# Two attention blocks on one core: the transposed maxima go to another bank and another place in TensorE's order, and some maximum steps are grouped in pairs

### Which function is being tuned?

```python
# layer 0                                     # T = 1024 positions, 8 heads of 64
x = _group_norm(hidden_states, gn_gamma, gn_beta).reshape(B, C, T).transpose(0, 2, 1)
q, k, v = x @ wq.T + bq, x @ wk.T + bk, x @ wv.T + bv          # split in 8 heads
scores = jnp.einsum('bhid,bhjd->bhij', q * scale, k)
probs = jax.nn.softmax(scores, axis=-1)
ctx = jnp.einsum('bhij,bhjd->bhid', probs, v)
out = _layer_norm(ctx @ wo.T + bo, ln_gamma, ln_beta)
return out.transpose(0, 2, 1).reshape(B, C, H, W) + residual
# layer 1: group norm, q k v by one qkv_w, the same softmax attention,
#          proj_w @ attn + proj_b + x, and no layer norm
```

### What does the change do?

The transposed maxima of units 1 to 7 are written to the first bank of `max_ps` and no longer to `work_ps`. For the maxima of units 1 to 6 the transposes stand right behind the projection of queries in step 3, ahead of the two value steps; where there is no such projection (unit 7's maxima) they stay at the end of the step. TensorE's first maximum step of units 2 to 7 now waits until ScalarE has copied the transposed maxima of the unit before. Between images of the second layer, the maximum steps come two at a time behind every second output tile; the odd one of each pair is written to the two banks that held `acc_ps` and `work_ps`, now one tile. ScalarE's program keeps its order.

```diff
-        acc_ps = psum("acc_ps", [P, HALF])
-        work_ps = psum("work_ps", [P, HALF])
+        acc_work = psum("acc_work", [P, 2, HALF])
+        acc_ps, work_ps = acc_work[:, 0, :], acc_work[:, 1, :]
...
+        def rows_ps(u):
+            return max_ps[:, 0, :] if u else acc_ps[:, :]
+        def max_place(u, m, pairs):
+            return acc_work if pairs and u == 0 and m % 2 else max_ps
...
-            def max_step(i, u, m):
+            def max_step(i, u, m, pairs=False):
...
+                if m == 0 and u > 1:
+                    pe.wait_ge(m_done.sem, m_done.at(i, u))
...
-                pe.wait_ge(max_done.sem, max_done.at(i, MAXES * u + m))
+                pe.wait_ge(max_done.sem, max_done.at(i, MAXES * u + max(m - pairs, 0)))
+                if pairs and m == 1:
+                    pe.wait_ge(ctx_raw.sem, ctx_raw.at(i, 0))
+                    pe.wait_ge(l_taken.sem, l_taken.at(i, 0))
                 for head in range(2):
-                    mm = pe.matmul(max_ps[:, head, :], q_high[OWN[head], u % 2, columns_of(it)],
+                    mm = pe.matmul(max_place(u, m, pairs)[:, head, :], q_high[OWN[head], u % 2, columns_of(it)],
...
             def max_rows(i, u):
                 pe.wait_ge(max_both.sem, max_both.at(i, u + 1))
-                if u:
-                    fill_work((m_done, m_done.at(i, u + 1)))
-                else:
+                if u == 0:
                     pe.wait_ge(ctx_raw.sem, ctx_raw.at(i, 0))
...
                         if s == Q_STEP and u + 2 < UNITS:
                             q_tile(i, layer, u + 2)
+                            max_rows(i, u + 1)
...
-                        if s == STEPS - 1 and not last:
+                        if s == STEPS - 1 and u == UNITS - 2:
                             max_rows(i, u + 1)
...
                     if more:
-                        max_step(i + 1, 0, n)
+                        if layer == 0:
+                            max_step(i + 1, 0, n)
+                        elif n % 2 == 0:
+                            max_step(i + 1, 0, n, pairs=True)
+                            max_step(i + 1, 0, n + 1, pairs=True)
                         if n in V_BEHIND:
                             v_tile(i + 1, following, V_BEHIND[n])
```

More of the change, by code:

```diff
@@ L453, in max_rows @@
                 pe.wait_ge(max_both.sem, max_both.at(i, u + 1))
-                if u:
-                    fill_work((m_done, m_done.at(i, u + 1)))
-                else:
+                if u == 0:
                     pe.wait_ge(ctx_raw.sem, ctx_raw.at(i, 0))
-                rows = work_ps if u else acc_ps
                 for it in range(QUERY_TILES):
-                    mm = pe.transpose(rows[0:D + 1, columns_of(it)], neg_max[:, it, :], identity)
+                    mm = pe.transpose(rows_ps(u)[0:D + 1, columns_of(it)], neg_max[:, it, :], identity)
                 mm.then_inc(mt_acc.sem, 1)
@@ L657, in take_max @@
                 act.wait_ge(s_acc.sem, s_acc.at(i, max(KT * (u - 1), 0)))
-                nc.scalar.activation(m_rows[0:D + 1, u % 2, :], (work_ps if u else acc_ps)[0:D + 1, :], ACT.Copy).then_inc(m_done.sem, 1)
+                nc.scalar.activation(m_rows[0:D + 1, u % 2, :], rows_ps(u)[0:D + 1, :], ACT.Copy).then_inc(m_done.sem, 1)
             def exp_step(i, u, jt):
@@ L702, in body @@
                             take_sum(i, u - 1)
-                        if s == Q_STEP and u + 2 < UNITS:
-                            split_q(i, layer, u + 2)
                         if s == STEPS - 1 and u + 1 < UNITS:
+                            if u + 2 < UNITS:
+                                split_q(i, layer, u + 2)
                             take_max(i, u + 1)
@@ L828, in take_v, with row_max @@
                     .then_inc(v_done.sem, 1)
-            def row_max(i, u, m):
+            def row_max(i, u, m, pairs=False):
                 half, it = m // QUERY_TILES, m % QUERY_TILES
@@ L834, in row_max @@
                     dve.wait_ge(max_both.sem, max_both.at(i, u))
-                nc.vector.tensor_reduce(half_max[:, half, it, :], max_ps[:, :, :], AX_X, ALU.max, negate=True)\
+                nc.vector.tensor_reduce(half_max[:, half, it, :], max_place(u, m, pairs)[:, :, :], AX_X, ALU.max, negate=True)\
                     .then_inc(max_done.sem, 1)
@@ L942, in body @@
                     if more and n < MAXES:
-                        row_max(i + 1, 0, n)
+                        if layer == 0:
+                            row_max(i + 1, 0, n)
+                        elif n % 2 == 0:
+                            row_max(i + 1, 0, n, pairs=True)
+                            row_max(i + 1, 0, n + 1, pairs=True)
                         if n == MAXES - 1:
```

### What did one profiled run look like?

One profiled execution on the slowest core, in us unless ns is written; L12 is line 12 of the kernel. 1 busy time (PEld: TensorE's weight loads), 2 busy tenths in 40 slices (PEclk: granted clock), 3 DMA queues, 4 the chain that ended last, 5 costly groups with the idle time before them and its releaser, 6 DMA issues.

```text
span 4169.5 us, 60606 instructions
## 1 busy us (share of the span) xinstructions
PE 4097.9 (98%) x21312; PEld 2332.6 (56%) x21312; DVE 2472.8 (59%) x3102; ACT 1640.1 (39%) x2069; POOL 2410.6 (58%) x1162
## 2 busy tenths in 40 slices
PE   8999999999999999998999999999999999999999
PEld 5555555555555555555555555555555555555554
DVE  5665666666666566665666556465564656546454
ACT  3434534345343452434434335243352424424243
POOL 3746737467374673745737548375683746737365
PEclk9999999999999999999999999999999999999999
DMA  2011010110101101011110010101001010010101
GB/s 83 21 32 40 21 51 21 32 40 21 51 21 33 39 21 51 21 31 56 35 59 26 31 41 21 51 21 41 31 21 51 21 56 26 16 51 16 51 1 36
DMA packets 108695, 144.82 MB, mean 35 GB/s; under 512 B 6848, under 2 KB 72512, under 8 KB 108224
## 3 DMA queue, kind: packets, MB, share of 16 engines
q1 hardware_dynamic: 108480, 141.51, 10.8%
HBM read 107.93 MB, written 33.55 MB: 34 GB/s over the span
## 4 chain that ended last, share of the span: by engine, by line
PE 91%; DVE 3%; ACT 2%; issue 1%; DMA 1%; POOL 1%; ACTq 0%; SPq 0%; DVEq 0%; POOLq 0%
PE acc_ps L507 21%; PE scores_ps L478 15%; PE work_ps L393 14%; PE scores_ps L534 11%; PE max_ps L448 8%; PE scores_ps L435 8%; PE scores_ps L485 5%; PE scores_ps L393 3%; PE work_ps L515 3%; PE work_ps L460 2%; DVE xn L802 1%; DVE half_max L835 1%; ACT x_in L638 1%; ACT e L668 1%; DMA x_res<-in_x 1%
## 5 line engine op out<-in xcount | busy, mean ns | idle before, releaser
L1030 POOL TENSOR_TENSOR e_sum<-e_sum,e 128x1024 f32<-128x1024 f32 x768 | 1869.4, 2434 | 355.2 <-ACT e L668 313.8
L835 DVE TENSOR_REDUCE half_max<-max_ps 128x2 f32<-128x1024 f32 x1024 | 1253.3, 1224 | 835.7 <-PE max_ps L448 835.5
L668 ACT ACTIVATE e<-scores_ps 128x1024 f32<-128x1024 f32 x1024 | 997.5, 1023 | 684.5 <-PE scores_ps L485 668.2
L507 PE MATMUL acc_ps<-e,v 128*64 128x512 f32 x4096 | 991.6, 605 | 0.0
L1027 POOL TENSOR_TENSOR e_sum<-e 128x1024 f32<-128x1024 f32 x128 | 307.0, 2399 | 899.5 <-ACT e L668 899.5
L393 PE MATMUL work_ps<-xn,wqk 128*128 128x512 f32 x2496 | 644.3, 406 | 14.3 <-DVE xn L802 10.5
L393 PEld LDWEIGHTS work_ps<-xn,wqk 128*128 128x128 f32 x2496 | 459.0, 191 | 192.5 <-issue 91.0
L507 PEld LDWEIGHTS acc_ps<-e,v 128*64 128x64 f32 x4096 | 248.4, 136 | 465.1 <-issue 443.4
L448 PE MATMUL max_ps<-k_high,q_high 64*128 64x512 f32 x2048 | 469.8, 455 | 33.8 <-DVE half_max L835 33.8
L848 DVE RECIPROCAL inv_sum<-inv_sum 128x128 f32<-128x128 f32 x512 | 451.1, 920 | 60.1 <-ACT inv_sum L680 59.6
L448 PEld LDWEIGHTS max_ps<-k_high,q_high 64*128 64x128 f32 x2048 | 192.1, 184 | 446.3 <-issue 264.5
(11 more groups left out here) (88 smaller groups left out, 3078.7 us busy)
## 6 DMA issues: line engine op xcount, KB each, us to landing
x_in<-middle SPq DMA_DIRECT2D x64, 512.0 KB, 3.5
x_in<-in_x SPq DMA_DIRECT2D x56, 512.0 KB, 3.5
x_res<-in_x SPq DMA_DIRECT2D x64, 256.0 KB, 3.1
middle<-y_out SPq DMA_DIRECT2D x64, 256.0 KB, 2.4
x_res<-middle SPq DMA_DIRECT2D x64, 256.0 KB, 3.2
out<-y_out SPq DMA_DIRECT2D x64, 256.0 KB, 2.0
heads_out<-in_x SPq DMA_DIRECT2D x4, 512.0 KB, 6.3
wo<-in_wo SPq DMA_DIRECT2D x2, 1024.0 KB, 8.0
```

The source lines that it names most:

```text
L507: mm = pe.matmul(acc_ps[OWN[head], :], v[:, jt, at:at + D], e[:, jt % RING, head, :], start=jt == 0, stop=jt == KT - 1)
L668: nc.scalar.activation(e[:, jt % RING, :, :], scores_ps[:, 2 * (jt % 2):2 * (jt % 2) + 2, :], ACT.Exp)\
L835: nc.vector.tensor_reduce(half_max[:, half, it, :], max_ps[:, :, :], AX_X, ALU.max, negate=True)\
L1030: nc.gpsimd.tensor_tensor(total, total, new, ALU.add).then_inc(sum_done.sem, 1)
```

### How long did it take before?

| | |
|---|---|
| time, median of 3 runs | 4171.04 us (4169.41 to 4171.78) |
| profiled execution: its time / its span | 4171.31 us / 4169.5 us |
| TensorE busy, share of the span | 4097.9 us, 98% |
| VectorE / ScalarE / GpSimd busy | 59% / 39% / 58% |
| TensorE's share of the chain of waits | 91% |
| TensorE's waits for VectorE's row maxima | 33.8 us in all, 33 times |
| mean granted TensorE clock | 0.996 |

### Faster or slower?

New time over old: 0.9925, so faster.

| | before | after |
|---|---|---|
| time, median of 6 runs each | 4168.92 us (4167.53 to 4171.78) | 4139.6 us (4135.7 to 4142.78) |
| ratio | | 0.9925, 95% interval 0.9914 to 0.9935 |
| profiled execution: its time / its span | 4171.31 / 4169.5 us | 4142.78 / 4141.0 us |
| TensorE busy | 4097.9 us | 4073.5 us |
| TensorE's waits for row maxima | 33.8 us, 33 times | 30.5 us, 29 times |

A forecast was written before the change was run, and what follows sets the result against it. The prediction took TensorE, 98% busy, as the bound. Moved transposes (13.4 us) and paired maximum steps (5.3 us) summed to 18.7 us: 4171.0 - 18.7 = 4152 us, range 4137 to 4163.

The forecast's parts named there:

- The bound: Whole kernel: TensorE, 98% busy, sets the time, so only what shortens its own order counts; no matmul is removed.
- The transposes' term: Six transpose sets per image and layer, moved behind the float32r projection: 0.44 us instead of 0.58, 96 places, 13.4 us.
- The readiness of the maxima: At the moved transposes: row maxima complete before the projection hands over; ScalarE copies them about 2 us before TensorE's new wait.
- the feared half microsecond at each place: ScalarE's copy of the maxima comes late for the first maximum step at 96 places: about 4200 us; slower given 0.04.
- The pairs' term: Between second-layer images: second maximum step 0.24 us instead of 0.43, value tile unchanged at 2.99; 0.19 us per pair, 5.3 us.
- The range: Whole kernel's forecast time: 4137 to 4163 us around 4152; faster by over 0.2% given 0.85.
- products with v that become cheaper behind a float32 transpose: Possible extra gain at the products behind moved transposes, up to 0.15 us a place; the sum assumed an unchanged 1.87 us.
- The wait for work_ps: Moving the transposes' wait for this shared buffer brings nothing, as no wait on it shows.

### Why was the prediction right, and which step failed?

**The bound: right.** The prediction held that TensorE's own order sets the end, and that only what shortens it counts. It was 98% busy before and after, with the same 21312 matmuls, and the time fell by 29.3 us, from 4168.92 to 4139.6.

**The main cause of the outcome:** fewer changes of the part of the array that TensorE uses. Transposes behind the products with v go from 128 rows x 64 columns to the whole array, and behind the projection they stay on it; a value tile behind an output tile stays on the whole array, behind a maximum step it comes from 64 x 128. Each change shows 0.14 to 0.26 us, with the first weight load coming late: behind the products it starts after up to 0.81 us of idle weight loads, while behind the projection the transposes' first load runs 0.24 us ahead of its matmul. The number that shows it: with the transposes put between the two halves of the products, in the new bank, with the new waits and with the pairs kept, the kernel took 4169.49 us, 29.0 us of the 29.3 lost again through two more changes of shape at each of 96 places (0.29 us a place by the spacing of the row sums, 28 us). It is the shape and not the number type: with the value tile put between the two maximum steps of a pair, which adds two changes of shape at 21 places and no turn between float32 and float32r, the kernel took 4148.52 us, 8.0 us of the gain lost.

**The transposes' term, 13.4 us: right in size, with the cause left open.** It was taken from the one kind of place where they already stood behind a float32r product of full shape: 0.44 us against 0.58. The trace after has 0.43 or 0.44 us for all 96 moved sets, the products behind them cost the assumed 1.87 us, and with the transposes moved alone the kernel took 4152.41 us, 17.4 us less than before (10 to 22). The prediction named the places by the types of the neighbours; the shape is the cause, and that both pointed to the same place here was luck.

**The readiness of the maxima: right, with a smaller slack than said.** The copy of the maxima was forecast to end about 2 us before TensorE's new wait, an estimate worked out from no row; it ended 1.0 us before. The transposes ended at 3008.22 us and the copy takes 0.58, which leaves 1.2 us before the maximum step at 3010.01 at best, and ScalarE first wrote the queries' high part (to 3008.51). No wait came of it: TensorE never waited for this copy, and the feared half microsecond at each place (4200 us) did not occur.

**The pairs' term, 5.3 us: the step that failed.** The prediction took 2.99 us for a value tile directly behind an output tile, from a projection behind the row sums, because both follow float32 work. But the row sums use 128 x 64 of the array and the output tile all of it. Without that change the value tile costs 2.73 us. The price of the second maximum step, 0.24 us, was right. In place of 0.19 us, three pairs of a gap save 0.45 us and the fourth 0.38, 1.69 us a gap by the whole stretch and 11.8 us at seven gaps. With the pairs alone the kernel took 4154.77 us, 15.0 us less than before (9 to 19). This term accounts for 6.5 us of the 10.6 us by which the forecast gain fell short; the cause of the other 4 us is open, and the variation between runs of one kernel (7 us from the lowest to the highest after) is of that size.

**The range: held in part by luck.** The prediction allowed for products with v that become cheaper behind a float32 transpose, up to 0.15 us a place. They did not, 1.87 us before and after. At 96 places that would have been 14 us, about as much as the range (4137 to 4163) reaches below the forecast of 4152. The measured 4139.6 us lies in that room, brought there by the pairs and the open 4 us.

**The wait for work_ps: right.** The transposes no longer wait until the last user of the shared bank has been read; the prediction gave this no gain, as no such wait showed. In the kernel with the transposes between the products, which has the new bank and the new waits, the transposes cost 0.58 us as before. Only in the image in which the weights are exchanged does something go with the new bank and place: 10.8 us of waits for row maxima in that kernel and 11.2 in the changed one, in place of 13.7.

**What the mechanism is made of.** The Trainium skill, page "TensorEngine Tiling (Array Packing)", section Tiling Modes, Key Properties, states that a change of the tiling mode drains TensorE. The traces agree in that each such change costs time (0.14 to 0.26 us) and a stay in one mode none. How much of the price is a drain and how much is the first weight load that was not made ahead (0.14 us for 64 or 65 columns, 0.19 us for the 128 of projections and maximum steps, by the records of single loads), no run here tells apart.

### What carries over to other kernels?

When TensorE is the bound, write its order down with the rows and columns of the array behind each entry, and group by that shape first: here each change avoided was worth 0.14 to 0.26 us, whatever the types. To price a new neighbourhood, look for a row whose predecessor has the same shape as the new predecessor; a row that shares only the type misled here (2.99 us forecast, 2.73 measured). In the trace such a change is seen by a first weight load that comes late: the idle time before it is longer than between the loads of the work in front (behind float32 work 0.76 to 0.81 us here, where 0.24 to 0.29 is the rhythm inside it; behind float32r work 0.24 to 0.37 us, where the loads else follow each other almost without a gap). A late first load alone is no proof: in the first layer seven of the eight sets of transposes behind the layer norm's transposes, of the same shape, took 0.56 us, and their first load came 0.12 us after VectorE had completed the row maxima. So look first whether the load waited for data.

### What did the runs show of the hardware that was not expected?

- A turn between float32 and float32r on the same shape cost next to nothing: a value tile behind an output tile takes 2.73 to 2.77 us, where twelve matmuls inside float32r work take 2.73, and an output tile behind a value tile 3.43 us, eight times its own rhythm of 0.43.
- What looks like a price of the type is there without a turn of types: a maximum step takes 0.43 us behind a float32r value tile, as behind a float32 output tile, and 0.24 behind work on its own shape. An output tile takes 3.63 us behind a maximum step and 3.43 behind a value tile, though maximum step and value tile are both float32r.
- Transposes with 65 columns count as full shape: their weights are loaded 0.24 us ahead behind a 128 x 128 projection, and a value tile behind them pays nothing (2.73 us). From 64 to 65 columns, though, costs 0.14 us.
